# Four-part transformer block: the experts' up product with weights as the loaded operand, and queues reordered at the stages' borders

### Which function is being tuned?

```python
x = x + _L0_xattn_ref(_layernorm(x), ctx_1024, ...)
x = x + _L0_ffn_ref(_layernorm(x), ...)
x = x + _L1_xattn_ref(_layernorm(x), ctx_1024, ctx_1024, mask, ...)
x = x + _L1_ffn_ref(_layernorm(x), ...)

# inside _L0_ffn_ref, after the attention (E = 8, K = 2, F = 256, H = 128)
    hn2 = layernorm(x1, ln2_w, ln2_b).reshape(s * b, h)
    logits = hn2 @ router_w.T
    rp = jax.nn.softmax(logits, axis=-1)
    topw, topi = jax.lax.top_k(rp, K)
    gates = jnp.sum(jax.nn.one_hot(topi, E) * topw[..., None], axis=1)
    hmid = jax.nn.gelu(jnp.einsum('th,ehf->tef', hn2, w1), approximate=False)
    y = jnp.einsum('tef,efh->th', hmid * gates[:, :, None], w2)
    return x1 + y.reshape(s, b, h)
```

### What was edited?

In the experts, ScalarE copies the two w1 blocks of a pair to a fixed place (`w1_now`); TensorE loads these as the stationary operand and streams the tokens, so that the hidden tile comes out transposed. ScalarE's gelu writes it directly to `hrT`. The transposes back, VectorE's copy of them and one step of the pipeline are gone. At the end of B the scatters of the last but one group are split around a normalisation, and VectorE treats the last attended tile ahead of the routing. At the start of C VectorE sums the first group's rows itself, the gathers are ordered anew, and ScalarE makes keys and values ahead of the normalisation. In C's passes ScalarE copies the turned tile ahead of the last gelu and the values; TensorE's output product waits for the queries where it waited for the values.

```diff
@@ GpSimd, B
                 if f == NG:
-                    b_send(f - 2)
+                    b_send(f - 2, 0)
                 if 1 <= f <= NG:
                     pool_rstd(gp, L2, f - 1, small2)
+                if f == NG:
+                    b_send(f - 2, 1)
@@ GpSimd, start of C
-            y_rows(0)
-            y_rows(1)
-            gp.wait_ge(C["first_in"], 16)
-            y_sum(0)
-            y_rows(2)
+            y_rows(0, 0, 1)
+            y_rows(1, 0)
+            pool_rstd(gp, L1, NG, small)
+            y_rows(1, 1)
             gp.wait_ge(C["others_in"], 16)
-            pool_rstd(gp, L1, NG, small)
             c_bias(0)
             y_sum(1)
-            y_rows(3)
+            y_rows(2, 0, 1)
             pool_rstd(gp, L1, NG + 1, small)
+            y_rows(3, 0, 1)
             y_sum(2)
@@ ScalarE, experts
+            def x_weights(n):
+                for t in range(2):
+                    of = act.value_load(expert_i[0:1, 2 * n + t:2 * n + t + 1], min_val=0, max_val=NE - 1)
+                    act.activation(w1_now[:, n % 2, t, :], e_w1[:, bass.ds(of, 1), :].rearrange("p a f -> p (a f)"), ACT.Copy).then_inc(E["w1"], 1)
+            act.wait_ge(R["row_index"], 2)
+            x_weights(0)
+            x_weights(1)
+            for n in range(PAIRS):
                 act.wait_ge(E["u"], n + 1)
+                if n >= 2:
+                    act.wait_ge(E["d"], n - 1)
+                act.activation(hrT[:, n % 2, :, :, :], banks[:, 2 + n % 2, :].rearrange("p (t f k) -> p t f k", t=2, f=EB), ACT.Gelu).then_inc(E["hrT"], 1)
+                if n + 2 < PAIRS:
+                    x_weights(n + 2)
@@ ScalarE, C's passes
-                    c_gelu(f - 1, 0, 1, 2, 3)
+                    c_gelu(f - 1, 0, 1, 2)
+                if now:
+                    act_turned(act, H, NG + f)
+                if prev:
+                    c_gelu(f - 1, 3)
                 if nxt:
-                    act.wait_ge(H["pv"], (NG + f + 1) * GT)
                     act_values(act, H, NG + f + 1, v_all[:, f + 1, :, :])
-                if now:
-                    act_turned(act, H, NG + f)
@@ ScalarE, start of C
+            act_keys(act, H, NG, 1, kv_all[:, 0, :])
+            act_values(act, H, NG, v_all[:, 0, :, :])
             c_norm(0)
             c_rows(0)
             act_queries(act, H, NG, 1, 5)
-            act_keys(act, H, NG, 1, kv_all[:, 0, :])
-            act_values(act, H, NG, v_all[:, 0, :, :])
@@ VectorE, B's passes
+                if f == NG - 1:
+                    dve_attended(dve, H, f, 3, 5)
                 if prev:
                     b_route(f - 1)
-                if now:
+                if f < NG - 1:
                     dve_attended(dve, H, f, 3, 5)
@@ VectorE, start of C
+            dve.wait_ge(Y["rows0"], 2 * GT * 16)
+            step(dve.tensor_tensor(out=yg[:, 0, 0, :, :], in0=yg[:, 0, 0, :, :], in1=yg[:, 0, 1, :, :], op=ALU.add))
+            dve.wait_ge(C["first_in"], 16)
+            step(dve.tensor_tensor(out=x_all[:, 0:GT, :], in0=x_all[:, 0:GT, :], in1=yg[:, 0, 0, :, :], op=ALU.add))
             c_stats(0)
@@ TensorE, experts
             def x_up(n, par, of):
                 pe.wait_ge(E["hx"], (n + 1) * 2)
-                if not (isinstance(n, int) and n < 2):
-                    pe.wait_ge(E["hr"], n - 1)
-                for t in range(2):
-                    last = mm(pe, banks[:, 2 + par, t * EF:(t + 1) * EF], hx[:, par, t, :], e_w1[:, bass.ds(of[t], 1), :].rearrange("p a f -> p (a f)"))
-                last.then_inc(E["u"], 1)
-
-            def x_hidden_T(n, par):
-                pe.wait_ge(E["hr"], n + 1)
-                if not (isinstance(n, int) and n < 2):
+                pe.wait_ge(E["w1"], (n + 1) * 2)
+                if n >= 2:
                     pe.wait_ge(E["hrT"], n - 1)
                 for t in range(2):
                     for f in range(EB):
-                        last = pe.transpose(banks[:, 4 + par, (t * EB + f) * P:(t * EB + f + 1) * P], hr[:, par, t, f * P:(f + 1) * P], ident[:, :])
-                last.then_inc(E["ht"], 1)
+                        last = mm(pe, banks[:, 2 + par, (t * EB + f) * P:(t * EB + f + 1) * P], w1_now[:, par, t, f * P:(f + 1) * P], hx[:, par, t, :])
+                last.then_inc(E["u"], 1)
@@ TensorE, order of an experts' step
-                if 3 <= k:
-                    x_down(k - 3, (k + 1) % 2, of.pop(k - 3))
                 if k < PAIRS:
                     of[k] = [expert(k, 0)]
                     x_tokens(k, k % 2, k % GBUF, (k // GBUF + 1) * 32)
-                if 2 <= k < PAIRS + 2:
-                    x_hidden_T(k - 2, k % 2)
                 if 1 <= k < PAIRS + 1:
                     x_up(k - 1, (k + 1) % 2, of[k - 1])
+                if 2 <= k:
+                    x_down(k - 2, k % 2, of.pop(k - 2))
@@ TensorE, C's passes
                     if now:
-                        pe.wait_ge(H["vs"], (NG + f + 1) * 4)
+                        pe.wait_ge(H["q_out"], NG + f + 1)
                     pe_out(pe, H, NG + f - 1, weight("d_o"), 5)
```

More of the change, by code:

```diff
@@ L206, in build @@
         gates = carve([P, GBUF, 2, 1])
-        hr = carve([P, 2, 2, EF])
+        w1_now = carve([P, 2, 2, EF])
         hrT = carve([P, 2, 2, EB, P])
@@ L278, in build @@
         R = sems("r", "picks step ranked index doubled sent0 sent1 counted laid spread row_index moved yp_in yp_T yp")
-        E = sems("e", "gx0 gx1 gx2 gx3 t hx u hr ht hrT d y stored0 stored1")
+        E = sems("e", "gx0 gx1 gx2 gx3 t hx w1 u hrT d y stored0 stored1")
         Y = sems("y", "rows0 rows1")
@@ L536, in b_residual, with b_send @@
                 gp.tensor_tensor(out=og[:, :, :], in0=x1[:, :, :], in1=x_all[:, bass.ds(f * GT, GT), :], op=ALU.add).then_inc(B["res"], 1)
-            def b_send(n):
+            def b_send(n, *halves):
                 gp.wait_ge(R["doubled"], (n + 1) * 2)
                 gp.wait_ge(R["index"], (n + 1) * 2)
-                for k in range(2):
+                for k in halves:
                     for t in range(GT):
@@ L551, in b_pass @@
                 if f == NG:
-                    b_send(f - 2)
+                    b_send(f - 2, 0)
                 if 1 <= f <= NG:
                     pool_rstd(gp, L2, f - 1, small2)
+                if f == NG:
+                    b_send(f - 2, 1)
                 if 2 <= f < NG:
-                    b_send(f - 2)
+                    b_send(f - 2, 0, 1)
                 if 1 <= f <= NG:
@@ L571, in _ @@
                 b_pass(f)
-            b_send(NG - 1)
+            b_send(NG - 1, 0, 1)
             gp.wait_ge(R["row_index"], 2)
@@ L597, in c_pass @@
                 if f + 4 < NG:
-                    y_rows(f + 4)
+                    y_rows(f + 4, 0, 1)
                 if f + 2 < NG:
@@ L602, in c_pass, with y_rows @@
                     y_sum(f + 3)
[L604 to L607, removed]
+            def y_rows(f, *ranks):
+                if f >= 3:
+                    gp.wait_ge(C["x2"], f - 2)
+                for k in ranks:
                     for t in range(GT):
@@ L615, in y_sum @@
                 gp.tensor_tensor(out=yg[:, f % 2, 0, :, :], in0=yg[:, f % 2, 0, :, :], in1=yg[:, f % 2, 1, :, :], op=ALU.add).then_inc(C["half"], 1)
-                gp.wait_ge(C["half"], f + 1)
+                gp.wait_ge(C["half"], f)
                 gp.tensor_tensor(out=x_all[:, f * GT:f * GT + GT, :], in0=x_all[:, f * GT:f * GT + GT, :], in1=yg[:, f % 2, 0, :, :], op=ALU.add).then_inc(C["x2"], 1)
@@ L820, in _ @@
                 b_pass(f)
-            def x_hidden(n, par):
-                act.wait_ge(E["u"], n + 1)
[L824 to L832, removed]
+            def x_weights(n):
[6 more added lines that the diff above has]
+            for n in range(PAIRS):
+                act.wait_ge(E["u"], n + 1)
+                if n >= 2:
[3 more added lines that the diff above has]
+                    x_weights(n + 2)
             def c_norm(f):
@@ L895, in c_pass @@
                     act.activation(xq_T[:, :, :], banks[:, 6, :].bitcast(BF16)[:, 0:G].rearrange("p (t k) -> p t k", t=GT), ACT.Copy).then_inc(C["q_out"], 1)
-                    c_gelu(f - 1, 0, 1, 2, 3)
-                if nxt:
-                    act.wait_ge(H["pv"], (NG + f + 1) * GT)
-                    act_values(act, H, NG + f + 1, v_all[:, f + 1, :, :])
+                    c_gelu(f - 1, 0, 1, 2)
                 if now:
                     act_turned(act, H, NG + f)
+                if prev:
+                    c_gelu(f - 1, 3)
+                if nxt:
+                    act_values(act, H, NG + f + 1, v_all[:, f + 1, :, :])
             for w in range(2):
@@ L1197, in x_rows @@
                 dve.tensor_scalar(out=hx[:, par, :, :], in0=banks[:, par, 0:2 * P].rearrange("p (t k) -> p t k", t=2), scalar1=col("ln2w"), scalar2=col("ln2b"), op0=ALU.mult, op1=ALU.add).then_inc(E["hx"], 1)
-            def x_turned(n, par):
-                dve.wait_ge(E["ht"], n + 1)
```

(18 more changed lines are left out.)

### Where does the old version spend its time?

The page is one execution under the profiler, slowest core; times in us unless marked ns, Lnnn a source line. Parts: engine busy times, 40 slices in busy tenths (PEclk is TensorE's granted clock), DMA queues, the critical chain, the costliest instruction groups (busy, mean ns, idle before and its releaser), DMA issues.

```text
span 993.9 us, 15183 instructions
## 1 busy us (share of the span) xinstructions
PE 747.2 (75%) x5287; PEld 549.0 (55%) x5287; DVE 615.4 (62%) x1821; ACT 506.1 (51%) x975; POOL 409.9 (41%) x495
## 2 busy tenths in 40 slices
PE   4789989774898889988229999317888878878833
PEld 3466667552677767777217777204656556555522
DVE  3567766422578877777344554414677877878764
ACT  3677776444466655553201122004576676677554
POOL 4356645323033444544467664487444421110100
PEclk9999999876799887898559999757988988999775
DMA  9100000004000001111113333511001000000000
GB/s 300 49 12 22 22 12 12 11 22 96 2 11 18 28 25 31 34 33 34 32 43 84 95 90 81 135 36 43 10 14 33 18 16 11 1 12 12 1 11 21
DMA packets 37274, 39.06 MB, mean 39 GB/s; under 512 B 5393, under 2 KB 30033, under 8 KB 36945
## 3 DMA queue, kind: packets, MB, share of 16 engines
q1 hardware_dynamic: 30800, 24.70, 8.9%
q0 software_dynamic: 6400, 13.40, 5.2%
HBM read 22.71 MB, written 15.37 MB: 38 GB/s over the span
## 4 chain that ended last, share of the span: by engine, by line
PE 50%; DVE 21%; ACT 15%; POOL 6%; issue 6%; DMA 2%; DVEq 0%; SPq 0%; ACTq 0%; POOLq 0%
PE banks L1393 39%; PE banks L1439 4%; PE banks L1389 3%; DVE mx L938 3%; ACT arena L654 3%; POOL arena L610 2%; ACT arena L642 2%; ACT arena L686 2%; DVE am L1282 2%; PE banks L1745 2%; DVE arena L940 2%; ACT arena L677 2%; POOL xs_scratch L544 1%; PE banks L1728 1%; DVE arena L951 1%
## 5 line engine op out<-in xcount | busy, mean ns | idle before, releaser
L1393 PE MATMUL banks<-arena 128*128 128x128 f32 (+2 forms) x2304 | 251.4, 357 | 16.1 <-DVE arena L951 10.7
L1393 PEld LDWEIGHTS banks<-arena 128*128 128x128 f32 (+1 forms) x2304 | 195.4, 177 | 72.7 <-issue 42.3
L1389 PE MATMUL banks<-ident,arena 128*128 128x128 f32 x320 | 56.7, 306 | 89.0 <-ACT arena L642 54.8
L1389 PEld LDWEIGHTS banks<-ident,arena 128*128 128x128 f32 x320 | 40.5, 156 | 112.6 <-issue 68.7
L666 ACT ACTIVATE arena<-banks 128x512 f32<-128x512 f32 x128 | 68.9, 596 | 61.0 <-PE banks L1439 60.9
L1393 PE MATMUL banks<-w_t,arena 128*128 128x128 f32 x448 | 71.5, 319 | 33.5 <-ACT arena L670 17.4
L938 DVE TENSOR_REDUCE mx<-banks 128x16 f32<-128x1024 f32 x64 | 78.1, 1220 | 25.4 <-PE banks L1393 24.8
L1393 PEld LDWEIGHTS banks<-w_t,arena 128*128 128x128 f32 x448 | 64.9, 226 | 46.1 <-ACT arena L660 16.7
L1393 PE MATMUL banks<-arena,w_t 128*128 128x512 f32 x160 | 87.8, 653 | 3.2 <-ACT arena L677 1.5
L1439 PE MATMUL banks<-ident,arena 128*128 128x128 f32 x512 | 76.8, 306 | 10.1 <-DVE arena L940 9.7
L581 POOL DMA_INDIRECT arena<-xs_scratch,row_i x72 | 68.0, 944 | 34.5 <-DVE arena L1197 18.3
(11 more groups left out here) (246 smaller groups left out, 1333.3 us busy)
## 6 DMA issues: line engine op xcount, KB each, us to landing
y_scratch<-arena SPq DMA_DIRECT2D x36, 128.0 KB, 2.3
ctx_now<-in_ctx SPq DMA_DIRECT2D x8, 256.0 KB, 3.2
x_scratch<-arena SPq DMA_DIRECT2D x8, 256.0 KB, 2.4
x_scratch<-arena SPq DMA_DIRECT2D x16, 128.0 KB, 2.3
out<-arena SPq DMA_DIRECT2D x8, 256.0 KB, 2.3
x_all<-x_scratch SPq DMA_DIRECT2D x2, 896.0 KB, 9.0
arena<-xs_scratch,row_i POOLq DMA_INDIRECT x72, 2.6
row_vec<-in_rows SPq DMA_DIRECT2D x1, 1024.0 KB, 9.7
```

Of the source, the lines that this page charges most:

```text
L1389: last = pe.transpose(bank_tiles(bank)[:, t, :], tiles[:, t, :], ident[:, :])
L1393: return pe.matmul(dst, lhsT, rhs, start=start, stop=stop, skip_group_check=True)
```

### How long did it take before?

| what | value |
|---|---|
| median of 3 runs | 995.2 us (991.1 to 997.8) |
| profiled execution, time and span | 995.61 us, 993.9 us |
| busy share PE, DVE, ACT, POOL | 75%, 62%, 51%, 41% |
| chain that ended last: PE, DVE, ACT, POOL, issue | 50%, 21%, 15%, 6%, 6% |
| mean granted TensorE clock | 0.857 |
| first scatter of the last but one group (B's end) | 476.68 us |
| experts, first transpose to the last down product's end | 521.04 to 628.55 us |
| a GpSimd scatter or gather, mean, with 0.30 us before the next | 0.97 us, 0.95 us |
| first gather of the experts' results, first normalisation of C | 631.67 us, 664.04 us |

### What was predicted before the run?

The prediction took no single engine as the bound, but four places on the chain of waits: 5 + 13 + 15 + 10 = 43 us gained, so 952 us, 80% range 940 to 970.

### Did it help?

New time over old: 0.952, so faster.

The kernel after the change takes 941.9 us (median of 4 runs, 940.45 to 944.13), the kernel before 993.15 us beside it (4 runs). The ratio is 0.952, interval 0.944 to 0.960.

| stretch (begins and ends at) | before | after | difference |
|---|---|---|---|
| start of the program to the last addition of B (x1) | 477.8 | 474.9 | -2.9 |
| from there to the first gather of tokens | 34.4 | 29.3 | -5.1 |
| to the first gather of the experts' results | 119.5 | 100.9 | -18.6 |
| to the first addition of the last stage | 77.8 | 63.5 | -14.3 |
| to the last addition of it (seven passes) | 247.2 | 236.5 | -10.7 |

The account below looks back on a forecast made before the run.

Parts of the forecast that it names:

- four places of the change: Second attention's end, experts, border before the third attention, last stage's passes: all on the chain of waits, 43 us together.
- The experts: Experts' stage: TensorE is the limit at about 2.95 us a pair; net 0.33 us less a pair, 12 us in 36.
- the shorter pipeline: Experts' stage: about 1 us saved besides the 12 us from the pairs.
- a dearer up product: Experts, TensorE: eight short instructions at 1.13 us a pair where four long ones took 0.86 us.
- the gathers' fit: Experts, GpSimd: two gathers of 1.26 us each fit into 2.65 us a pair, though closely.
- The fear: Experts: ScalarE's register loads and dynamic copies could gate at 4 us a pair, ending near 1003 us; over 1% slower 0.02.
- End of the second attention: Border after it: last normalisation's power starts earlier, with four scatters ahead instead of eight; gain 5 to 6 us.
- Start of the last stage: Border before the third attention: first power waits for 12 gathers instead of 24 and a GpSimd sum; gain 15 us.
- The passes: Last stage: turned tile copied ahead of gelu and value copies frees 1.5 us a pass, 10 us over seven.
- TensorE's clock: Last stage: named, with VectorE at 80%, as making the 10 us term the least certain; no size given.

### Why was the prediction right, and where a term was wrong?

The forecast was 952 us (940 to 970) and clearly faster; the kernel took 941.9 us, 51 us less than before where 43 us had been forecast. All four places of the change did lie on the chain that sets the end, and each, put alone into the kernel before, made its own stretch shorter by about what it is worth in the whole: the experts' rewrite 18.8 us (18.6 in the whole), the start of the last stage 15.1 us (14.3), the order in its passes 9.9 us (10.7), the end of the second attention 7.3 us (7.3). The whole times of these four kernels lie 16.9, 22.2, 18.9 and 7.7 us under the kernel before, 66 us together and so more than the 51 us of the whole change. They add up less well than the stretches, since code that does not differ takes different times: the start of the last stage in its old form took 77.8 us in one trace and 83.3 us in others.

**Main cause.** The largest part is the experts' stage: 100.9 us from the first gather of tokens to the first gather of results, where it was 119.5 us, and 100.7 us with this rewrite alone on the kernel before. Taking the weights as the loaded operand gives the hidden tile already turned, so TensorE has no transposes back, and its time for a pair in which it waits for nothing falls from 2.93 to 2.21 us. The next parts are the start of the last stage (77.8 to 63.5 us), its passes (247.2 to 236.5 us) and the end of the second attention (7.3 us).

**The experts: right mechanism, term too small, and another limit.** The forecast took 2.65 us a pair with TensorE as the limit, a gain of 13 us with the shorter pipeline. It added the 0.60 us of the transposes and charged 0.27 us for a dearer up product, as if eight short instructions took 1.13 us. In the chain of waits those 1.13 us belong to the down product, which ends a pair, and include about 0.24 us up to the next pair's first transpose, which come once a pair, before and after the change. The starts of the weight loads give the price of each part. Before, from the first load of one part to that of the next (timeline, weight loads):

```profile
591.13 0.20 PEld L1728 LDWEIGHTS banks<-ident,arena 128*128 128x128 f32 x2 [0.16 <-issue]
...
591.30 0.47 PEld L1745 LDWEIGHTS banks<-ident,arena 128*128 128x128 f32 x4
...
591.74 0.73 PEld L1393 LDWEIGHTS banks<-e_w,arena 128*128 128x128 f32 x4
...
592.92 0.74 PEld L1393 LDWEIGHTS banks<-e_w,arena 128*128 128x128 f32 x6 [0.45 <-issue]
```

and after:

```profile
554.22 0.20 PEld L1727 LDWEIGHTS banks<-ident,arena 128*128 128x128 f32 x2 [0.30 <-issue]
...
554.39 0.97 PEld L1392 LDWEIGHTS banks<-arena 128*128 128x128 f32 x8
...
555.28 0.97 PEld L1392 LDWEIGHTS banks<-e_w,arena 128*128 128x128 f32 x8
```

The transposes back held the queue for 0.44 us (591.30 to 591.74), the old up product for 1.18 us (591.74 to 592.92), the new one for 0.89 us (554.39 to 555.28); only the eight records that end a pair hold it for 1.14 us (555.28 to the next pair's first load at 556.42). The up product became cheaper by 0.29 us, not dearer: 0.73 us a pair are gone, which would be 26 us over 36 pairs. The old one was four records of 256 columns whose streamed weights TensorE addressed by a register, the new one is eight of 128 columns at a fixed address; which of the two makes it cheaper was not tested. The Trainium skill, "TensorE: Matmul & The Clock Gate", section "Wait — 56ns, not 53.3ns?", gives 55.6 ns from one matmul of 128 columns to the next at the full clock; the sixteen records of 1.79 us here are 112 ns each, twice that, and no run here tells why a float32 record takes twice as long.

Of those 26 us only 18.6 arrive, since the limit passes to GpSimd: 72 gathers at 1.25 us are 90 us, against 36 x 2.21 = 80 us of TensorE. The forecast had called the gathers' fit into its 2.65 us a pair close, and left TensorE as the limit; two gathers fit into 2.65 us, but not into 2.21 us. With the second gather of most pairs left out of the kernel after the change, TensorE took 2.26 us a pair on average, and the stage from the first gather of tokens to the first gather of results 94.5 us, 6.5 us less than with all gathers and 25.0 us less than before the change; the kernel took 933.2 us. The Trainium skill, "DMA: Bandwidth & Descriptors", section "SWDGE vs HWDGE vs iDMA", says that for DMAs issued from GpSimd software on it computes the descriptors. The trace agrees, with 0.94 us of GpSimd for each gather of 128 rows.

**ScalarE's new work was no limit.** The fear that its register loads and copies would gate the experts at 4 us a pair did not come true: a copy takes 0.42 us with 0.2 to 0.3 us in front, the gelu 0.60 us, together about 1.9 us a pair, within the 2.21 us. With half of the gathers left out, the trace shows no wait of TensorE for ScalarE in the stage.

**End of the second attention: right, slightly small.** Forecast 5 to 6 us, measured 7.3 us, alone and in the whole: 5.1 us behind the last addition of this attention, where the scatters were split (34.4 to 29.3 us), and 2.2 us ahead of it, where the attended tile is taken before the routing (24.3 to 22.1 us) and 1 us had been estimated. The two edits were always made together, so the split between them is by place. Before, the last tile's division and its turn stood between the finished picks and the ranks on TensorE, 2.3 us (472.18 to 474.52); after it is 0.1 us.

**Start of the last stage: right.** Forecast 15 us, measured 14.3 us, and 15.1 us with this part alone on the kernel before. The first normalisation stood behind 24 gathers and a sum in GpSimd's queue; with 12 ahead of it, and the sum on VectorE, it comes 17.5 us sooner after the first gather. The second group's normalisation then arrives 1.8 us late, which may account for a part of the 3 us between the two numbers. VectorE's sum, the reordered gathers and the earlier keys and values were only tried together.

**The passes: the number was right, the reason only by half.** Forecast 10 us from 1.5 us a pass, measured 10.7 us. The forecast had it that TensorE's output product, waiting for the turned copy, holds each pass up by 1.5 us. At an equal granted clock a middle pass is only 0.6 to 1 us shorter and all seven 5 to 7 us; the output product starts 2.7 us sooner behind the tile's transposes (2.13 instead of 4.88 us), but the exponentials wait for gelu, values and table load on ScalarE, and only the 0.60 us of the turned copy left that chain. The rest goes with TensorE's clock, which the forecast named only as an uncertainty: it was granted at 0.93 over these passes instead of 0.88. That the number fits in spite of this is luck. The clock is not chance alone, though: in five traces with the old order the passes took 244.3 to 247.2 us, in three with the new one 230.6 to 237.3 us, and with the old order put back into the kernel after the change they took 245.6 us and the kernel 948.1 us. In the old order TensorE waited 2.58 us in each of the first six passes and then ran its output product more slowly in 25 of 30 cases (up to 2.05 us where it takes 1.06 us in the new order); no run tests whether that wait is what lowers the clock.

### What carries over to other kernels?

Price a block on TensorE by the starts of successive weight loads, not by the duration of a like block elsewhere in the chain, which can include a gap behind it (1.13 us against 0.89 us here); and when a product's result is transposed afterwards, ask first whether the operands can be swapped. Once an engine is relieved, compute what the next one needs for the same work: here 2 x 1.25 us of gathers stood above TensorE's new 2.21 us and kept back over a quarter of the gain (18.6 of 26 us arrived). At a border between stages, count what stands in the queue ahead of the first small operation of the next stage: 12 gathers and a sum taken from in front of it gave 14 us. And compare traces by stretch and by granted clock: the clock changed with an edit to the order of work (0.88 to 0.92 or more over the passes), and with that a part of the gain.

### What did the runs show of the hardware that was not expected?

- TensorE's granted clock moves between its two levels, 1.2 and 2.4 GHz, within one stage, and differs between runs of the same code (0.851 to 0.879 on average over the runs of the kernel before). The start of the last stage in its old form took 77.8 us with 0.67 of the clock and 83.2 to 83.3 us with 0.60 or 0.61 in three other kernels that leave it untouched; TensorE had been mostly idle ahead of it. The Trainium skill, "TensorE: Matmul & The Clock Gate", section "What's actually happening", names half rate as the idle state and full rate as the busy one. The trace agrees on the levels: short windows read 0.50 (630 to 631 us after the change) or 1.00 (553 to 558 us). A change that only shifts work may move several microseconds this way, so passes were compared at equal clock here.
- A small VectorE product of two tensors stalls beside GpSimd's wide addition. In the eight traces the 128x32 product below runs 64 times. In the 40 cases where GpSimd's addition begins while it runs, it took 1.45 to 1.99 us and ended within about 0.1 us of that addition (here 469.50 and 469.44); in the 4 cases where it began in the tail of the addition, 0.24 to 0.29 us; in the other 20, 0.19 us. So what came first, the product, was held until the later addition was done. What they contend for was not tested.

```profile
467.65 1.85 DVE L1080 TENSOR_TENSOR probs<-t 128x32 f32<-128x32 f32 x1
468.16 1.28 POOL L536 TENSOR_TENSOR arena<-arena,x_all 128x512 f32<-128x512 f32 x1
```
